# The cell of a recurrent layer: input gate by sigmoid, and i*g + h*c by one interleaved prefix scan instead of two VectorE operations

## What was changed

The input gate is sigmoid of the whole argument, and its weights, inputs and bias are no longer halved; i and g are two activations with a semaphore each. The cell is no longer kept doubled. The gate i is written to the odd elements of keep_i, whose even elements are set to zero once; g and hc are written to the even and odd elements of g_hc. The scan computes state = keep_i * state + g_hc over 64 elements. At an even element the state becomes g, at the next it becomes i * g + hc, which is the cell; it lies at stride 2 in PSUM.

```diff
-                    for k, half in enumerate((0.5, 1.0, 0.5)):
+                    for k, half in enumerate((1.0, 1.0, 0.5)):
...
+        cells, tc = ps[:, 7, 0:2 * B], ps[:, 7, 2 * B:3 * B]
+        cell = cells.rearrange("p (b k) -> p b k", k=2)[:, :, 1]
...
-                    act.wait_ge(z_ig, t + 1)
-                    nc.scalar.activation(T[:, 0:2, :], ps[:, bank:bank + 2, col:col + B],
+                    act.wait_ge(z_i, t + 1)
+                    nc.scalar.activation(keep_i[:, :, 1], ps[:, bank, col:col + B],
+                                         ACT.Sigmoid).then_inc(t_ig, 1)
+                    act.wait_ge(z_g, t + 1)
+                    nc.scalar.activation(g_hc[:, :, 0], ps[:, bank + 1, col:col + B],
                                          ACT.Tanh).then_inc(t_ig, 1)
                     act.wait_ge(z_o, t + 1)
-                    nc.scalar.activation(T[:, 2, :], ps[:, bank + 2, col:col + B],
+                    nc.scalar.activation(gate_o[:, :], ps[:, bank + 2, col:col + B],
                                          ACT.Tanh).then_inc(t_o, 1)
                     act.wait_ge(c_new, t + 1)
-                    nc.scalar.activation(tc[:, :], cell[:, :], ACT.Tanh, scale=0.5).then_inc(t_c, 1)
+                    nc.scalar.activation(tc[:, :], cell, ACT.Tanh).then_inc(t_c, 1)
...
-            link(nc.vector.memset(cell, 0.0))
+            link(nc.vector.memset(cells, 0.0))
+            nc.vector.memset(keep_i[:, :, :], 0.0).then_inc(keep_zero, 1)
+            dve.wait_ge(keep_zero, 1)
...
-                    nc.vector.scalar_tensor_tensor(out=hc[:, :], in0=hs[:, bass.ds(t, 1), :].rearrange("p a b -> p (a b)"),
-                                                   scalar=0.5, in1=cell[:, :], op0=ALU.mult,
+                    nc.vector.scalar_tensor_tensor(out=g_hc[:, :, 1], in0=hs[:, bass.ds(t, 1), :].rearrange("p a b -> p (a b)"),
+                                                   scalar=0.5, in1=cell, op0=ALU.mult,
                                                    op1=ALU.mult).then_inc(c_done, 1)
                     between(t)
-                    dve.wait_ge(t_ig, t + 1)
-                    nc.vector.scalar_tensor_tensor(out=ig[:, :], in0=T[:, 0, :], scalar=1.0, in1=T[:, 1, :],
-                                                   op0=ALU.add, op1=ALU.mult).then_inc(c_done, 1)
-                    dve.wait_ge(c_done, 2 * t + 2)
-                    nc.vector.tensor_tensor(cell[:, :], hc[:, :], ig[:, :], ALU.add).then_inc(c_new, 1)
+                    dve.wait_ge(c_done, t + 1)
+                    dve.wait_ge(t_ig, 2 * t + 2)
+                    nc.vector.tensor_tensor_scan(cells, keep_i[:, :, :].rearrange("p b k -> p (b k)"),
+                                                 g_hc[:, :, :].rearrange("p b k -> p (b k)"), 0.0,
+                                                 ALU.mult, ALU.add).then_inc(c_new, 1)
...
-                        product(k, h_lo if t else h_zero, (None, z_ig, z_o)[k])
+                        product(k, h_lo if t else h_zero, (z_i, z_g, z_o)[k])
```

More of the change, by code:

```diff
@@ L183, in build @@
         logits_T = work[:, 0, :, :].rearrange("p q d -> p (q d)")
-        T = sb("T", [P, 3, B])
-        hc = sb("hc", [P, B])
-        ig = sb("ig", [P, B])
+        gate_o = sb("gate_o", [P, B])
+        keep_i = sb("keep_i", [P, B, 2])
+        g_hc = sb("g_hc", [P, B, 2])
         logit = sb("logit", [P, TILES, E])
@@ L202, in build @@
         ps = ctx.enter_context(nc.psum_tensor("ps", [P, 8, BANK], F32))
-        cell, tc = ps[:, 7, 0:B], ps[:, 7, 2 * B:3 * B]
+        cells, tc = ps[:, 7, 0:2 * B], ps[:, 7, 2 * B:3 * B]
+        cell = cells.rearrange("p (b k) -> p b k", k=2)[:, :, 1]
         mk = [h_T[:, k, :].rearrange("p (g e) -> p g e", e=E) for k in range(3)]
@@ L282, in build @@
         first_in = sem("first_in")
-        z_ig = sem("z_ig")
+        z_i = sem("z_i")
+        z_g = sem("z_g")
         z_o = sem("z_o")
         t_ig = sem("t_ig")
+        keep_zero = sem("keep_zero")
         t_o = sem("t_o")
@@ L562, in steps @@
                     t = 2 * STEPS * i + s
-                    act.wait_ge(z_ig, t + 1)
-                    nc.scalar.activation(T[:, 0:2, :], ps[:, bank:bank + 2, col:col + B],
+                    act.wait_ge(z_i, t + 1)
[3 more added lines that the diff above has]
+                    nc.scalar.activation(g_hc[:, :, 0], ps[:, bank + 1, col:col + B],
                                          ACT.Tanh).then_inc(t_ig, 1)
                     act.wait_ge(z_o, t + 1)
-                    nc.scalar.activation(T[:, 2, :], ps[:, bank + 2, col:col + B],
+                    nc.scalar.activation(gate_o[:, :], ps[:, bank + 2, col:col + B],
                                          ACT.Tanh).then_inc(t_o, 1)
                     act.wait_ge(c_new, t + 1)
-                    nc.scalar.activation(tc[:, :], cell[:, :], ACT.Tanh, scale=0.5).then_inc(t_c, 1)
+                    nc.scalar.activation(tc[:, :], cell, ACT.Tanh).then_inc(t_c, 1)
                     between(t)
+            act.wait_ge(keep_zero, 1)
             for i in range(BLOCKS // 2):
@@ L933, in steps @@
                     t = 2 * STEPS * i + s
-                    nc.vector.scalar_tensor_tensor(out=hc[:, :], in0=hs[:, bass.ds(t, 1), :].rearrange("p a b -> p (a b)"),
-                                                   scalar=0.5, in1=cell[:, :], op0=ALU.mult,
+                    nc.vector.scalar_tensor_tensor(out=g_hc[:, :, 1], in0=hs[:, bass.ds(t, 1), :].rearrange("p a b -> p (a b)"),
+                                                   scalar=0.5, in1=cell, op0=ALU.mult,
                                                    op1=ALU.mult).then_inc(c_done, 1)
                     between(t)
-                    dve.wait_ge(t_ig, t + 1)
-                    nc.vector.scalar_tensor_tensor(out=ig[:, :], in0=T[:, 0, :], scalar=1.0, in1=T[:, 1, :],
-                                                   op0=ALU.add, op1=ALU.mult).then_inc(c_done, 1)
-                    dve.wait_ge(c_done, 2 * t + 2)
-                    nc.vector.tensor_tensor(cell[:, :], hc[:, :], ig[:, :], ALU.add).then_inc(c_new, 1)
+                    dve.wait_ge(c_done, t + 1)
[3 more added lines that the diff above has]
+                                                 ALU.mult, ALU.add).then_inc(c_new, 1)
                     dve.wait_ge(t_o, t + 1)
                     dve.wait_ge(t_c, t + 1)
-                    nc.vector.scalar_tensor_tensor(out=h_hi[:, :], in0=T[:, 2, :],
+                    nc.vector.scalar_tensor_tensor(out=h_hi[:, :], in0=gate_o[:, :],
                                                    scalar=1.0, in1=tc[:, :], op0=ALU.add,
                                                    op1=ALU.mult).then_inc(hi_done, 1)
-                    nc.vector.scalar_tensor_tensor(out=hs[:, t + 1, :], in0=T[:, 2, :],
+                    nc.vector.scalar_tensor_tensor(out=hs[:, t + 1, :], in0=gate_o[:, :],
                                                    scalar=1.0, in1=tc[:, :], op0=ALU.add,
```

## What the kernel has to compute

```python
def step(carry, xs):
    h, c = carry
    xi_t, xf_t, xg_t, xo_t = xs
    i_t = jax.nn.sigmoid(xi_t + h @ V_i)
    ...
    g_t = jnp.tanh(xg_t + h @ V_c)
    o_t = jax.nn.sigmoid(xo_t + h @ V_o)
    c_new = h * c + i_t * g_t
    h_new = o_t * jnp.tanh(c_new)
    return ((h_new, c_new), h_new)
```

## The kernel as it stood

| | |
|---|---|
| time, median of 3 runs | 1322.03 us (1321.51 to 1322.21) |
| span of the profiled execution | 1320.4 us |
| the 256 steps in it | 153 to 652 us |
| TensorE busy in 153 to 652 us | 395.7 us |
| VectorE busy there | 298.0 us |
| ScalarE busy there | 151.0 us |
| granted TensorE clock there | 0.51 |

### Profiler output for the unedited kernel

The page is one execution under the profiler, slowest core; times in us unless marked ns, Lnnn a source line. Parts: engine busy times, 40 slices in busy tenths (PEclk is TensorE's granted clock), DMA queues, the critical chain, the costliest instruction groups (busy, mean ns, idle before and its releaser), DMA issues.

```text
span 1320.4 us, 26586 instructions
## 1 busy us (share of the span) xinstructions
PE 976.5 (74%) x8347; PEld 701.9 (53%) x8348; DVE 752.3 (57%) x2998; ACT 416.9 (32%) x1405; POOL 298.3 (23%) x292
## 2 busy tenths in 40 slices
PE   0840899987878877776488937388999988889960
PEld 0310677765655655555365334166767756666640
DVE  5889466665646756544574798733333334355325
ACT  0710322223522224422155625132333323323320
POOL 1047000000000000000000001677774067000676
PEclk9975655555555555555589868598999999989985
DMA  6000340000000000000000060133332133111443
GB/s 164 1 0 0 134 179 1 2 2 2 2 1 2 2 2 1 2 2 1 1 0 1 0 207 9 56 97 96 104 103 78 52 88 98 52 43 47 120 128 94
DMA packets 81515, 65.21 MB, mean 49 GB/s; under 512 B 12675, under 2 KB 75014, under 8 KB 80518
## 3 DMA queue, kind: packets, MB, share of 16 engines
q1 hardware_dynamic: 65440, 44.33, 10.8%
q0 software_dynamic: 8192, 16.79, 4.4%
q10 hardware_dynamic: 7782, 2.77, 0.8%
HBM read 30.82 MB, written 33.03 MB: 48 GB/s over the span
## 4 chain that ended last, share of the span: by engine, by line
PE 49%; DVE 20%; issue 9%; ACT 9%; POOL 9%; DVEq 2%; DMA 2%; SPq 1%; ACTq 0%; POOLq 0%
PE ps L1390 13%; PE ps L1557 7%; PE ps L1540 7%; PE ps L1331 4%; PE ps L1548 4%; POOL x_slots L436 4%; ACT T L564 3%; DVE ps L942 3%; DVE ig L939 3%; DVE h_hi L945 3%; ACT ps L570 3%; POOL nrm L448 2%; POOL cols L448 2%; PE ps L1461 2%; PE ps L1438 2%
## 5 line engine op out<-in xcount | busy, mean ns | idle before, releaser
L436 POOL DMA_INDIRECT x_slots<-nrm,slot x128 | 124.0, 969 | 738.3 <-DVE slot L1121 699.9
L1167 DVE TENSOR_TENSOR hid<-ps,hid 128x512 f32<-128x512 f32 x156 | 107.9, 692 | 159.3 <-PE ps L1540 104.1
L1390 PE MATMUL ps<-h_hi,Vp 128*128 128x32 f16 x2295 | 107.8, 190 | 100.7 <-DVE h_hi L945 99.5
L1540 PE MATMUL ps<-hid,x_T 128*128 x312 | 170.6, 630 | 0.1
L1557 PE MATMUL ps<-hid 128*128 x1248 | 167.2, 277 | 2.9 <-DVE y_out L1174 2.9
L1390 PEld LDWEIGHTS ps<-h_hi,Vp 128*128 128x128 bf16 x2295 | 81.2, 105 | 161.3 <-DVE h_hi L945 155.9
L1557 PEld LDWEIGHTS ps<-hid 128*128 128x128 f32 x1248 | 153.6, 194 | 3.7 <-issue 3.7
L633 ACT ACTIVATE hid<-ps 128x512 f32<-128x512 f32 x156 | 93.2, 597 | 187.7 <-PE ps L1548 186.5
L1331 PE MATMUL ps<-cols,Ux 128*128 128x128 f32 x384 | 150.8, 496 | 0.0
L564 ACT ACTIVATE T<-ps 128x64 f32<-128x64 f32 x256 | 57.3, 224 | 255.1 <-PE ps L1390 255.1
L1548 PEld LDWEIGHTS ps<-ident,hid 128*128 128x128 f32 x624 | 77.8, 144 | 99.4 <-issue 70.0
(11 more groups left out here) (212 smaller groups left out, 1453.7 us busy)
## 6 DMA issues: line engine op xcount, KB each, us to landing
x_in<-x_slots SPq DMA_DIRECT2D x156, 64.0 KB
y_slots<-y_out SPq DMA_DIRECT2D x156, 64.0 KB
x_slots<-hid SPq DMA_DIRECT2D x6, 1344.0 KB, 13.0
rows<-x SPq DMA_DIRECT2D x8, 512.0 KB, 10.5
hid<-L_ffn_W SPq DMA_DIRECT2D x16, 256.0 KB, 4.9
out<-rows SPq DMA_DIRECT2D x10, 256.0 KB
hid<-L_ffn_b SPq DMA_DIRECT2D x1, 2048.0 KB, 9.4
x_slots<-nrm,slot POOLq DMA_INDIRECT x128, 2.3
```

The source lines that it names most:

```text
L436: nc.gpsimd.indirect_dma_start(x_slots[n], bass.IndirectOffsetOnAxis(ap=slot[:, k, g:g + 1], axis=0), nrm[:, g, :], None).then_inc(scatter ...
L1167: nc.vector.tensor_tensor(h_pre[:, v, :], ps[:, v, :], b1e[:, bass.ds(e * F, F)], ALU.add).then_inc(biased, 1)
L1390: mm = nc.tensor.matmul(ps[:, bank0 + k, col:col + B], Vp[:, part, k * P:(k + 1) * P], h[:, :], start=False, stop=True, skip_group_check=True)
L1540: nc.tensor.matmul(ps[:, v, :], x_T[:, v, :], w1e[:, bass.ds(e * F, F)], start=True, stop=True).then_inc(up_done, 1)
```

## On the chip

The kernel now needs 1.3% less time.

The changed kernel takes 1304.78 us (median of 4 runs, 1303.66 to 1305.90), beside 1322.12 us for the kernel before on the same chip: a ratio of 0.9867, 95% interval 0.9853 to 0.9881, or 17.3 us less. Its profiled execution spans 1303.8 us, 16.6 us less than before.

The account below looks back on a forecast made before the run. The prediction took a chain around TensorE, ScalarE and VectorE to bound each recurrence step. 84 steps at 0.04 us and 172 at 0.16 us gave 3 + 28 = 31 us off 1322, hence 1292 us, range 1281 to 1312.

Parts of the forecast that it names:

- The chain sets the step: In the recurrence's 256 steps: a chain around TensorE, ScalarE and VectorE, not TensorE's work, sets the 1.95 us step.
- The scan's own duration: On VectorE in each step: one scan over 64 elements takes 0.29 us in place of 0.42 us, 0.13 us saved.
- The gates ready 0.03 us sooner: On ScalarE in each step: two activations of 0.19 us replace one of 0.22 us, the last ending about 0.03 us sooner.
- the scan starts behind the gates as soon as the product before it did: On VectorE in each step: the scan replaces ig and the cell's sum, with no term for a later start.
- TensorE's full steps would gain little: Some 84 steps where TensorE also does graph products or turns tiles: no idle time before h_hi products, 0.04 us gained each.
- Full gain in every step: In a recurrence step not filled by TensorE: scan and earlier gates together save 0.16 us; forecast for 172 steps only.
- A load of ScalarE's function table at each step: On ScalarE in each step: switching between sigmoid and tanh would cost far more than a slow scan; thought unlikely.

## Afterwards

### Why the prediction was right in its direction and too large in its gain

The forecast was 1292 us with a range of 1281 to 1312 us; the kernel took 1304.8 us. The gain was forecast at 30 us and came to 17.3 us.

- **The chain sets the step: right.** The forecast said that a ring through TensorE, ScalarE and VectorE, not TensorE's work, sets each of the 256 steps. A step fell from 1.954 to 1.881 us, and whatever was put on or taken off this ring came back 256 times: a superfluous wait before the product i * g in the kernel before cost 16.9 us.
- **The scan's own duration: right.** It was estimated at 0.29 us, at 2 ns an element, and takes 0.300 us, against 0.42 us for the two operations: 0.12 us saved where 0.13 was forecast. The Trainium skill, "DVE: opcode table, instruction layouts, handler registers and perf-mode slots", section "Datapath and trigger behaviour", says that the built-in scan runs at half throughput, since it routes its last result back to an earlier stage; the trace agrees: the scan needs 0.300 us for 64 elements, and a plain VectorE operation 0.285 us for 128.
- **The gates ready 0.03 us sooner: right in kind, about half in size.** With i and g as two activations and all else as before, VectorE's product i * g began 0.61 instead of 0.64 us after the first h_lo product in a plain step, but the kernel took only 3.7 us less (1317.3 beside 1321.0 us), which is 0.015 us a step. Strided writes and reads at 8 bytes changed nothing (1317.8 us).
- **What failed: the forecast took for granted that the scan starts behind the gates as soon as the product before it did.** This step failed, and it cost the most. The scan waits for the semaphore of hc, the product h * c, and then for the gates', and the last of these waits stands in VectorE's queue as an instruction of its own; from the end of the gates' activation it took 0.09 us to the scan (0.03, 0.02 and 0.04 us in the chain of waits) where one wait takes 0.02 us. With the waits in the other order, and nothing else changed, the kernel took 1286.8 us; with both producers counting on one semaphore, so that the scan has a single wait, 1286.65 us. So the change removed about 0.14 us a step and gave 0.07 us of it back to a queued wait: this order of two waits is why the kernel gained 17 us and not 36 (1322.4 less 1286.8 us). The Trainium skill, "Perfetto Trace Analysis", section "Identifying Dependency Chains", says that an instruction which waits on several engines may have semaphore instructions inserted ahead of it for the additional conditions; the trace agrees, with its piece of 0.02 us of VectorE's queue at the line of the gates' wait and the 0.04 us behind it.
- **TensorE's full steps would gain little: wrong.** The forecast gave 84 steps with graph products or transposes only 0.04 us instead of 0.16, 10 us in all, since TensorE went into the h_hi products there with no idle time. By the starts of the operation that makes the cell, the 64 steps with graph products fell from 1.962 to 1.882 us (first to 64th start 153.08 to 276.66 us before, 152.55 to 271.12 after), a gain of 0.080 us, and the 192 steps behind them, those with transposes among them, from 1.951 to 1.881, a gain of 0.070 us. With the single wait they fell to 1.818 (151.17 to 265.72) and 1.812 us. So these steps gained as much as the others, and the 10 us had no ground. No idle time before h_hi did not mean that TensorE was late: from the start of h_hi on VectorE to its first product passed 0.24 to 0.25 us in each of the 64 steps of the kernel before, as in a plain step, 0.26 us on average in the changed kernel and 0.29 us with the single wait. TensorE also needed less time for the same work. It was busy for 82.6, 82.0 and 81.7 us of the 90 us from 180 to 270 us (kernel before, changed, single wait), which by the lengths of the steps is 1.80, 1.71 and 1.65 us a step, at a granted clock of 0.54, 0.58 and 0.63 of full speed, a mean of spells at 1.2 and at 2.4 GHz.
- **The total was nearer than its terms, and that was luck.** Full gain in every step would have been 41 us by the forecast's 0.16 us. Measured with the waits in the other order it is 35.6 us, 0.14 us a step, 5 us less. The 10 us held back for full steps did not exist, and the 18 us that the queued wait took stood in no term. The first error hid a part of the second: 41 less 5 less 18 is about the 17.3 us that were measured.
- **A load of ScalarE's function table at each step: rightly held unlikely.** The trace of the changed kernel shows one load of 1.28 us before the first sigmoid, and one before the exponential of the router, which was done 8.3 us before the exponential's input came; the kernel before has neither. The first is on the chain, once:

```profile
150.80 0.02 issue
150.82 0.02 ACTq L566
150.84 0.03 issue
150.87 1.28 ACT L567
152.15 0.01 issue
152.16 0.20 ACT keep_i L567
```

The Trainium skill, "ScalarE: Activation LUTs", section "Table sets: the hidden batching unit", lists tanh beside sigmoid in one set, so that both are served by one load; the trace agrees, with 256 steps of both functions and one load before them.

### What to carry to other kernels

When a VectorE operation on a critical ring gets a second semaphore, look which of its waits ends last and write that one first, or let the producers count on one semaphore: here the order of two lines was worth 18 us of 1305. Cost a fused operation with the waits that it gathers, not by its duration alone. The chain of waits shows the price, as a piece of the engine's queue between the releaser and the operation; here h_hi still has the same piece, as its two waits too stand in the costly order (the output gate's first, the one for the cell's tanh last). Turning them was not tried.

### What the runs showed that was not expected

- A second wait that has long been met costs 0.06 to 0.07 us on VectorE if it is written ahead of the wait that ends last (16.9 us over 256 steps, put ahead of the product i * g in the kernel before). It costs nothing that these runs can tell if it is written behind it (1286.8 us, against 1286.65 us with a single wait).
- TensorE's granted clock was higher where the steps were shorter: 0.54, 0.58 and 0.63 of full speed in 180 to 270 us at steps of 1.96, 1.88 and 1.82 us. What made it rise was not tested.
- The stretch behind the recurrence is 2.5 us longer in the changed kernel (671.6 against 669.1 us). It is 669.2 to 671.5 us in the six other kernels, so part of it may be scatter. What it comes from was not settled.
